# Gathered embedding rows transposed by DMA in half words instead of on TensorE

## The diff under test

The transposes of gathered blocks on TensorE are gone. For each group of gathered blocks (four tables of a tile, or two in turn 0), ScalarE copies the 32-bit words into a buffer of 16-bit halves, all low halves of a block and then all high halves (`part_group`). SyncE issues one DMA that transposes the buffer in 16-bit elements (`turn_group`), and ScalarE copies the halves back beside each other into `vecs` (`keep_group`), which then parts the group two places on. The gathered rows lie in a ring of four groups, the parted ones in a ring of two and the transposed ones in a ring of three. The loads of tables and weights go from SyncE's queue to ScalarE's. The fifth group of small tables is gathered in turn 0 alone, so turns 3, 5 and 7 look it up by matmuls. The order of the work within a turn is laid out anew on TensorE and ScalarE; in the last turn layer 1's dense part comes ahead of the second tile's products, and 30 matmuls whose results nobody reads (`keep_running`) run while the pairs are made.

```diff
-TURNS_WITHOUT_LAST = (0, 3, 5, 7)
+TURNS_WITHOUT_LAST = (0,)
...
-    RING = 2
     G4 = 4
+    ROWS_RING = 4
+    PARTED_RING = 2
+    TURNED_RING = 3
...
-        rows = [sb(f"rows{r}", [P, (NGT + 2) * D]) for r in range(RING)]
+        rows = [sb(f"rows{r}", [P, G4 * D]) for r in range(ROWS_RING)]
+        parted = [sb(f"parted{r}", [P, G4, 2, D], uint16) for r in range(PARTED_RING)]
+        turned = [sb(f"turned{r}", [D, 2 * G4, P], uint16) for r in range(TURNED_RING)]
...
+            def turn_group(turn, k):
+
+                n, width = number_of(turn, k), len(group_of(turn, k))
+                sp.wait_ge(group_parted, n + 1)
+                if n >= TURNED_RING:
+                    sp.wait_ge(group_kept, n - TURNED_RING + 1)
+                sp.dma_start_transpose(turned[n % TURNED_RING][:, 0:2 * width, :],
+                                       parted[n % PARTED_RING][:, 0:width, :, :].rearrange("p v h d -> p (v h d)")
+                                       ).then_inc(turned_in[n % TURNED_RING], 16)
 
...
-            table_to_low(5)
+            for group in range(3):
+                ids_to_ring(0, group)
+            turn_group(0, 0)
             ids_to_ring(0, 3)
-            table_to_low(6)
-            table_to_low(7)
+            turn_group(0, 1)
+            turn_group(0, 2)
+            ids_to_ring(1, 0)
             dense_in_place(0)
-            ids_to_ring(1, 0)
-            sp.dma_start(w1d[:, :], w1_dense[:, :]).then_inc(weights_in, 16)
-            sp.dma_start(w1e[:, :], w1_again[:, :]).then_inc(weights_in, 16)
-            w1_source = w1_pairs.rearrange("(c k) n -> k c n", k=K1)
-            for lo, hi in PARTS1:
-                sp.dma_start(w1p[lo:hi, :, :], w1_source[lo:hi, :, :]).then_inc(weights_in, 16)
-            sp.dma_start(w2s[:, :, :], w2.rearrange("(c k) n -> k c n", k=P)).then_inc(weights_in, 16)
-            sp.dma_start(cols[:, :], columns[:, :]).then_inc(weights_in, 16)
-            for m in range(8, NMT):
-                table_to_low(m)
+            turn_group(0, 3)
...
+                if turn == 1:
+                    turn_group(turn, 0)
+                turn_group(turn, 1)
+                ids_to_ring(turn, 3)
+                dense_in_place(turn)
+                turn_group(turn, 2)
+                ids_to_ring(turn, 4)
+                turn_group(turn, 3)
+                if turn < TURNS - 1:
+                    ids_to_ring(turn + 1, 0)
+                turn_group(turn, 4)
+                turn_group(turn, 5)
+                if turn < TURNS - 1:
+                    ids_to_ring(turn + 1, 1)
+                turn_group(turn, 6)
+                turn_group(turn, 7)
+                if turn < TURNS - 1:
+                    ids_to_ring(turn + 1, 2)
+                    turn_group(turn + 1, 0)
...
+            for turn, k in ALL_GROUPS:
+                n = number_of(turn, k)
+                tile = turn * U + k // len(groups_in(turn))
+                if n >= ROWS_RING:
+                    pool.wait_ge(group_parted, n - ROWS_RING + 1)
+                for i, v in enumerate(group_of(turn, k)):
+                    at = index_at(tile, v)
+                    nc.gpsimd.indirect_dma_start(
+                        out=rows[n % ROWS_RING][:, i * D:(i + 1) * D], out_offset=None,
+                        in_=gather_tables[v][:, :],
+                        in_offset=bass.IndirectOffsetOnAxis(ap=index[:, at:at + 1], axis=0),
+                    ).then_inc(gathered[n % ROWS_RING], 16)
...
-            def transpose_group(turn, k):
-
-                u, g = divmod(k, len(groups_in(turn)))
-                tile = turn * U + u
-                r = tile % RING
-                group = groups_in(turn)[g]
-                times = len([t for t in range(r, tile + 1, RING) if g < len(groups_in(t // U))])
-                pe.wait_ge(gathered[r][g], times * 16 * len(group))
-                wait_bank(pe, "T", turn, k)
-                for i, v in enumerate(group):
-                    last = nc.tensor.transpose(bank_of("T", turn, k)[:, i * P:(i + 1) * P],
-                                               rows[r][:, v * D:(v + 1) * D], ident[:, :])
-                last.then_inc(vec_made, 1)
...
+            def keep_running(n):
+
+                for _ in range(n):
+                    nc.tensor.matmul(h2_ps[:, 0, :], w2_hi[:, 0, 0:P], h1_hi[:, 0, :], start=True, stop=True)
+
+            def to_first_half(turn):
+
+
+                if early(turn) < 2:
+                    look_up(turn, 1)
+                tile_pairs(turn, -1)
+                look_up(turn, 2)
+                look_up(turn, 3)
+                layer1(turn - 1, 0)
+                layer1(turn - 1, 1)
+                look_up(turn, 4)
+                if turn > 1:
+                    layer3(turn - 2)
+                gram(turn, 0, 0)
+                layer1(turn - 1, 2)
+                layer1(turn - 1, 3)
+                gram(turn, 0, 1)
...
             look_up(1, 0)
+            look_up(1, 1)
...
             turn = TURNS - 1
-            look_ups(turn)
-            layer1(turn - 1, 1)
-            n = len(groups_in(turn))
-            gram(turn, 0, 0)
+            to_first_half(turn)
             layer2(turn - 1)
-            gram(turn, 0, 1)
             layer3(turn - 1)
+            gram(turn, 1, 0)
+            layer1_begin(turn, 0)
+            layer1_dense(turn, 0)
+            layer1_dense(turn, 1)
+            layer1_begin(turn, 1)
+            layer1_dense(turn, 2)
+            layer1_dense(turn, 3)
             tile_pairs(turn, 0)
-            for k in range(n, 2 * n):
-                transpose_group(turn, k)
-            gram(turn, 1, 0)
-            layer1_dense(turn, 0)
             gram(turn, 1, 1)
+            pe.wait_ge(y_kept, turn)
+            keep_running(20)
             tile_pairs(turn, 1)
-            layer1_pairs(turn, 0)
-            layer1(turn, 1)
+            keep_running(10)
+            for o in range(C1):
+                layer1_pairs(turn, o)
...
+            def table_to_low(m):
+                source = matrix_tables[m].rearrange("(k c) d -> k c d", k=KV)
+                for lo, hi in PARTS:
+                    act.dma_start(table_raw[m][lo:hi, :, :], source[lo:hi, :, :]).then_inc(table_in[m], 16)
...
+            def part_group(turn, k):
+
+                n, width = number_of(turn, k), len(group_of(turn, k))
+                act.wait_ge(gathered[n % ROWS_RING], rows_count(n))
+                if n >= PARTED_RING:
+                    before = n - PARTED_RING
+                    act.wait_ge(turned_in[before % TURNED_RING], 16 * times_filled(before, TURNED_RING))
+                nc.scalar.copy(parted[n % PARTED_RING][:, 0:width, :, :],
+                               rows[n % ROWS_RING][:, 0:width * D].bitcast(uint16)
+                               .rearrange("p (v d h) -> p v h d", d=D, h=2)).then_inc(group_parted, 1)
+
             def keep_group(turn, k):
-                if dve_keeps(turn, k):
-                    return
-                act.wait_ge(vec_made, groups_before(turn) + k + 1)
-                u, g = divmod(k, len(groups_in(turn)))
-                group = groups_in(turn)[g]
-                nc.scalar.copy(vecs[:, u, :, place_of(group)],
-                               bank_of("T", turn, k)[:, 0:len(group) * P].rearrange("p (v b) -> p b v", b=P)
-                               ).then_inc(kept_act, 1)
+
+                n, u = number_of(turn, k), k // len(groups_in(turn))
+                group = group_of(turn, k)
+                place = place_of(group)
+                if turn > 0:
+                    act.wait_ge(gram_made, (turn - 1) * U + u + 1)
+                act.wait_ge(turned_in[n % TURNED_RING], 16 * times_filled(n, TURNED_RING))
+                nc.scalar.copy(vecs[:, u, :, place].bitcast(uint16),
+                               turned[n % TURNED_RING][:, 0:2 * len(group), :].rearrange("p w b -> p b w")
+                               ).then_inc(group_kept, 1)
+
+                if n + 2 < len(ALL_GROUPS):
+                    part_group(*ALL_GROUPS[n + 2])
...
+            def keep_to_first_half(turn):
+                if early(turn) < 2:
+                    keep_looked_up(turn, 1)
+                keep_pairs(turn, -1)
+                keep_group(turn, 1)
+                keep_looked_up(turn, 2)
+                keep_group(turn, 2)
+                keep_looked_up(turn, 3)
+                keep_group(turn, 3)
+                relu1(turn - 1, 0)
+                keep_group(turn, 4)
+                keep_looked_up(turn, 4)
+                if turn > 1:
+                    give_y(turn - 2)
+                keep_group(turn, 5)
+                relu1(turn - 1, 1)
+                raise_dense(turn)
+                keep_group(turn, 6)
+                keep_group(turn, 7)
+
+            for m in range(8):
+                table_to_low(m)
+            raise_table(0)
+            raise_table(1)
+            raise_table(2)
+            part_group(0, 0)
```

(123 more changed lines are left out.)

80 lines of the change are left out of this document (30 added, 50 removed).

## What the kernel has to compute

```python
e = jnp.stack([tbl_0[ids[:, 0]], ..., tbl_25[ids[:, 25]]], axis=1)
all_vecs = jnp.concatenate([dense_proj[:, None, :], e], axis=1)          # 2048 x 27 x 128
interactions = jnp.einsum('bnd,bmd->bnm', all_vecs, all_vecs)
rows, cols = np.triu_indices(27, k=1)
z = jnp.concatenate([dense_proj, interactions[:, rows, cols]], axis=1)
h = jnp.concatenate([z, dense_proj], axis=1)                             # 2048 x 607
h = jnp.maximum(h @ W_top1 + b_top1, 0.0)                                # 607 x 512
h = jnp.maximum(h @ W_top2 + b_top2, 0.0)                                # 512 x 256
y = h @ W_top3                                                           # 256 x 1
```

## The kernel as it stood

| what | us |
|---|---|
| median of 3 runs | 397.68 (392.62 to 398.57) |
| the profiled execution | 392.3 |
| its span | 390.5 |
| PE busy in the span | 332.6 (85%) |
| POOL busy | 264.0 (68%) |
| DVE busy | 257.5 (66%) |
| ACT busy | 112.6 (29%) |

### Profiler output for the unedited kernel

How to read it: one execution, slowest core, us unless ns; L and a number is a source line. 1 busy time by engine, 2 the same in 40 slices (tenths; PEclk the granted TensorE clock), 3 DMA queues, 4 the chain that set the end, 5 groups by cost and what they waited for, 6 DMA issues and landing times.

```text
span 390.5 us, 13708 instructions
## 1 busy us (share of the span) xinstructions
PE 332.6 (85%) x6272; PEld 308.0 (79%) x6272; DVE 257.5 (66%) x256; ACT 112.6 (29%) x191; POOL 264.0 (68%) x280
## 2 busy tenths in 40 slices
PE   0565878799899989998999998999899979998656
PEld 0565767798789988997989986988889978987545
DVE  4898659994759935981679763973499634922320
ACT  2334263223123331332142232323032222322111
POOL 6777777777777777777777777777777777750000
PEclk9998999899999999999999999999999989999969
DMA  6999952232423243324323243224324242210000
GB/s 169 257 248 244 220 149 77 74 82 70 105 81 86 75 124 80 73 59 114 85 65 101 56 123 85 80 52 119 84 60 103 55 117 58 56 47 3 5 0 3
DMA packets 18080, 36.55 MB, mean 94 GB/s; under 512 B 5638, under 2 KB 7310, under 8 KB 18022
## 3 DMA queue, kind: packets, MB, share of 16 engines
q0 software_dynamic: 8704, 17.84, 18.1%
q1 hardware_dynamic: 9302, 17.82, 17.7%
q10 hardware_dynamic: 16, 0.01, 0.0%
HBM read 35.64 MB, written 0.01 MB: 91 GB/s over the span
## 4 chain that ended last, share of the span: by engine, by line
PE 71%; POOL 9%; issue 7%; DVE 6%; ACT 3%; DMA 2%; ACTq 0%; DVEq 0%
PE vec_ps L374 17%; PE vec_ps L376 16%; PE gram_ps L406 12%; POOL rows L352 9%; PE h_ps L422 7%; PE h_ps L423 6%; PE h_ps L424 6%; PE vec_ps L391 5%; DVE select L708 2%; PE h_ps L470 2%; ACT vecs L574 1%; PE vec_ps L416 1%; DVE gram_b L759 1%; DMA rows<-tbl,index 1%; DVE table_lo L696 1%
## 5 line engine op out<-in xcount | busy, mean ns | idle before, releaser
L352 POOL DMA_INDIRECT rows<-tbl,index x272 | 263.1, 967 | 84.1 <-issue 81.4
L708 DVE TENSOR_TENSOR select<-ids,row_ps 125x1024 fp32r<-125x1024 int32 (+1 forms) x144 | 178.1, 1299 | 7.4 <-DMA ids<-ids_matrix 4.2
L374 PE MATMUL vec_ps<-select,table_hi 125*128 125x256 f32 x624 | 158.6, 294 | 21.1 <-DVE table_lo L696 13.3
L376 PE MATMUL vec_ps<-select,table_lo 125*128 125x256 f32 x624 | 154.4, 286 | 1.2 <-issue 1.2
L374 PEld LDWEIGHTS vec_ps<-select,table_hi 125*128 125x128 f32 x624 | 120.8, 194 | 26.5 <-issue 21.2
L376 PEld LDWEIGHTS vec_ps<-select,table_lo 125*128 125x128 f32 x624 | 121.8, 195 | 2.1 <-issue 2.1
L406 PE MATMUL gram_ps<-vecs 128*27 128x27 f32 x4096 | 52.9, 193 | 14.1 <-issue 9.3
L406 PEld LDWEIGHTS gram_ps<-vecs 128*27 128x27 f32 x4096 | 44.0, 104 | 24.0 <-issue 16.3
L759 DVE STREAM_TRANSPOSE gram_b<-gram_ps 128x864 f32<-128x864 f32 x16 | 17.3, 1082 | 65.9 <-PE gram_ps L406 65.9
L574 ACT COPY vecs<-vec_ps 128x512 f32<-128x512 f32 x36 | 29.2, 812 | 100.0 <-PE vec_ps L376 100.0
L590 ACT COPY vecs<-vec_ps 128x512 f32<-128x512 f32 (+1 forms) x69 | 42.6, 655 | 33.3 <-PE vec_ps L391 30.0
(11 more groups left out here) (47 smaller groups left out, 256.6 us busy)
## 6 DMA issues: line engine op xcount, KB each, us to landing
ids<-ids_matrix SPq DMA_DIRECT2D x36, 240.0 KB
rows<-tbl,index POOLq DMA_INDIRECT x272, 2.9
table_raw<-tbl SPq DMA_DIRECT2D x6, 480.0 KB
table_raw<-tbl SPq DMA_DIRECT2D x4, 600.0 KB
dense_t<-dense_by_dim SPq DMA_DIRECT2D x8, 128.0 KB
w1p<-w_pairs SPq DMA_DIRECT2D x1, 672.0 KB
ids<-ids_matrix SPq DMA_DIRECT2D x36, 10.0 KB
w2s<-w SPq DMA_DIRECT2D x1, 512.0 KB
```

Of the source, the lines that this page charges most:

```text
L352: nc.gpsimd.indirect_dma_start(out=rows[r][:, v * D:(v + 1) * D], out_offset=None, in_=gather_tables[v][:, :], in_offset=bass.IndirectOffs ...
L374: nc.tensor.matmul(half, table_hi[m][:, c, :], chosen, start=c == 0 and i == 0, stop=False, skip_group_check=True)
L376: last = nc.tensor.matmul(half, table_lo[m][:, c, :], chosen, start=False, stop=c == STEPS[group] - 1, skip_group_check=True)
L708: nc.vector.tensor_tensor(select[:, k % SELECT_RING, 0:half, :], ids[slot][:, i:i + 1, :].broadcast_to([KV, half, UB]), numbers, ALU.is_eq ...
```

## Timing with the edit

Run time went up by 8.7%.

The changed kernel takes 430.53 us (427.55 to 434.53), against 396.53 us (392.62 to 400.16) for the kernel before, timed beside it on the same chip: 1.087 times as long, 95% interval 1.081 to 1.092. The profiled execution has a span of 423.8 us instead of 390.5, so 33.3 us are to be found.

The account below looks back on a forecast made before the run. TensorE was taken as the bound (busy 38.04 of 40 us mid-run), GpSimd a close second. Transposes less look-ups gain about 12 us, the end 6; 18 less 2 for waits takes 397.7 to 382 us, range 364 to 406.

Parts of the forecast that it names:

- A transposing DMA that lands like a gather, in 2.9 us, hides behind five us of gathers: Gathered groups: if a transposing DMA lands in 2.9 us, like a gather, each group's five us of gathers hide it.
- 2 us were taken off for such waits: ScalarE, in order: copies waiting for a DMA stand ahead of copies freeing TensorE's banks; 18 us gain less 2.
- 26 us of transposes lie on the path: TensorE: 272 transposes removed, 30 us; turn 0's 4 us lay in idle time, leaving 26 us saved on the path.
- 120 more look-up matmuls cost 14.4 us: TensorE, three turns: the fifth look-up adds 120 matmuls at 0.12 us, so 14.4 us.
- 6 us less at the end: Last turn: faster layer 1 matmuls, and the last tile's transposes and copies off the path, save 6 us.
- some 4 us: Last turn, layer 1: 12 dense matmuls made earlier and the clock held up; its 36 others save some 4 us.
- Some 95 us more on ScalarE, at 1 us a copy: ScalarE: 66 groups, two copies each at about 1 us, add some 95 us, for which it has room on average.
- Slower, if transposes cost 4 us in each of seven turns, about 425 us: DMA transposes queued near 8.6 us each make ScalarE, then TensorE, lose 4 us net in seven turns; slower overall 0.21.

## Looking back

### Why the prediction was wrong

The prediction was 382 us, faster, with a range of 364 to 406. The kernel got slower, 430.53 us against 396.53.

**The main cause.** In turn 0 the transposing DMAs run while tables and weights are loaded, and land late; ScalarE works in order, so everything behind a copy that waits for one is late too. Landing took 13.5 and 16.4 us on the chain in turn 0, and 21.3 us for the copy with the longest wait, against 3.1 to 5.7 us in later turns, and the first tile's products came at 82.55 us instead of 53.22. With turn 0's ten groups transposed on TensorE again, ScalarE's turn 0 ordered for that (the dense copy right behind the first tile's groups, the loads of the weights issued at 23 us instead of 37), and all else as in the changed kernel, the first tile's products came at 53.90 us and the kernel took 406.5 us. With a ring of six gathered groups as well it took 405.61 us, span 402.6 instead of 423.8, so 21 of the 33 us of span. Moving the table work ahead of the waiting copies gave back 1.7 us of span in one run, and loading the weights later, with or without that, nothing: the wait moved to the next copies and ended 24 to 27 us after the loads began each time. With both moves the first tile's gathered groups were in place at 47.4 us, and its products still came at 82.19, as the dense copy stood behind a copy of the second tile that waited. So a better order on ScalarE might save part of the first tile's loss without TensorE; that was not tried.

**A transposing DMA that lands like a gather, in 2.9 us, hides behind five us of gathers.** This step failed, and in turn 0: 2 us were taken off for such waits, and ScalarE waited 22.8 us there for these DMAs. From turn 1 on they landed in 3.1 to 5.7 us where the trace shows it, longer than 2.9 us too, but that hid: the waits came to 5.9 us in seven turns. The price was taken from the gathers' median, and no row of the start was read, although the page before has the DMA engines busy for 90% or more of the time from about 10 to 49 us. A transposed group goes as about 1,038 packets under 512 B, on average 65 for each DMA engine, while in turn 0 the loads' larger packets (2,802 for 7.42 MB) are under way. The Trainium skill, "DMA: Bandwidth & Descriptors", section Queues, rings and completion order, says that each DMA engine takes packets from the queues that have work in turn. That fits late landings that follow the loads whenever they are issued, in the changed kernel and in three that moved them; the turns of single packets no run here shows.

**26 us of transposes lie on the path.** This step failed as well. Taking 174 of them, 19 us of TensorE's time, out of the kernel before made it 0.7% faster (0.2 to 1.2%), about 2.8 us: a busy TensorE was not a TensorE that set the pace with all that it did. In the changed kernel the turns with unchanged look-ups became 1.6 to 1.9 us shorter, where 32 transposes at 0.11 us make 3.5. There, VectorE's selections set the pace: with selections made for half of the samples, turns 2 to 7 took 14.5 us less. What paced the kernel before once its transposes were thinned out was not settled: its last turn ran at a granted clock of 0.88 instead of 1.00 and took 2.9 us longer, and GpSimd's gathers ended when they had ended before, though TensorE waited only 2.6 us for them.

**120 more look-up matmuls cost 14.4 us.** This nearly holds. The three turns that got the fifth look-up became 1.2, 3.4 and 2.6 us longer while the others became 1.6, 1.8 and 1.9 us shorter. The difference is about 12 us, and these three turns were also rid of 36 transposes each, not 32. Together with the step above, the later turns came to a loss of 1.9 us.

**6 us less at the end.** Nearly: the end from the last tile's mark fell from 20.23 to 15.97 us. With the unread matmuls ahead of it, layer 1 ran at 0.12 us a matmul, not at 0.21, and the granted clock behind the last mark was 1.00, not 0.83; no run left these matmuls out, so that they held the clock up is argued. The "some 4 us" of the sum is 3.2 when worked out (36 matmuls, 0.09 us less each).

**Some 95 us more on ScalarE, at 1 us a copy.** Mis-sized, as the put-together copy took 2.02 us: 154 us more. It was not what made the loss. ScalarE had room left, busy 266 of 424 us.

**Slower, if transposes cost 4 us in each of seven turns, about 425 us.** The number came near by luck, and the mechanism didn't: the waits fell in turn 0, once, turns 2 to 7 lost 1.9 us in all, and no landing that the trace shows in the later turns reached the 8.6 us of that way to slower.

**What stays open.** The run with turn 0 on TensorE and a ring of six is still 12 us of span behind the kernel before: 11 by the end of turn 1, 5 in turns 2 to 7, less 4 at the end. Its trace shows ScalarE without work for 10 us, at 24 to 34 us, while its queue issues ten loads, and a parting copy that waits 5.65 us for gathers. It also shows the second look-up of turn 1, which the change put ahead of the second tile's products, on TensorE from 62.98 to 68.4 us, when all copies of that tile had ended at 60.3. Which of these counts was not tried.

### What to carry to other kernels

Price a DMA from the stretch in which it will run: a DMA of many small packets that landed in 3 to 6 us in later turns took 12 to 24 us beside bulk loads on the chains read here, and an engine that works in order hands the wait on to all that stands behind it. Before work is taken off the busiest engine, look at who feeds it there: TensorE, 95% busy in the middle of the run, gave back 2.8 us for 19 us of work, and in the changed kernel a selection took VectorE 1.2 to 1.5 us to make and TensorE 1.0 to 1.2 us to use. A change that pays in the long middle can lose it all at the start, so the start is predicted by itself.

### What was not expected of the hardware

One transposing DMA of a 128 x 1024 block of 16-bit words went as about 1,038 packets and took on average 1.9 us of all 16 DMA engines, 1.23 us to issue on SyncE (at most 5.64 us), and 3.1 to 5.7 us to land in later turns, but 12 to 24 us on the chains of the start, beside the loads of tables and weights. ScalarE's copy of 128 x 1024 half words took 1.04 us when it wrote whole blocks, and 2.02 us when it gathered single words 256 bytes apart into runs of eight.
